# Ten rounded tiles turned by DMA instead of eight, four output buffers instead of three, and a new order of instructions

### Which function is being tuned?

```python
def _fake_quant_lastdim(x):
    s = jnp.max(jnp.abs(x), axis=-1, keepdims=True) / QMAX
    s = jnp.maximum(s, 1e-08)
    return jnp.clip(jnp.round(x / s), -QMAX, QMAX) * s

base = jnp.einsum('btd,od->bto', x, W)
logits = jnp.einsum('btd,ed->bte', x, Wr) + bias[:, None, :]
topw, topi = jax.lax.top_k(logits, 2)          # softmax of the two gives the gates
h = jnp.einsum('btd,erd->bter', x, A)
y = base + 2.0 * jnp.einsum('bter,bte,eor->bto', h, gates, B)
...
h = _layernorm(y, gamma, beta)
h = _dyn_quant_linear(h, w1, b1)               # both operands rounded by _fake_quant_lastdim
h = jax.nn.gelu(h, approximate=False)
h = _dyn_quant_linear(h, w3, b3)
return x + h
```

### What does the change do?

Token 5 of layer 1 and token 4 of layer 2 are turned by DMA instead of TensorE, which takes two calls each of `transpose_q` and `integers` out and puts two each of `narrow_q` and `turn_q` in. The output tiles go through four buffers instead of three. The calls of all five lists are put in another order; no other function is changed.

```diff
-OUT_BUFS = 3
+OUT_BUFS = 4
...
-BY_DMA = ((1, 2, 3, 4), (0, 1, 2, 3))
+BY_DMA = ((1, 2, 3, 4, 5), (0, 1, 2, 3, 4))
...
@@ SyncE (DMA queue)
             load_inputs()
             turn_weight(0, 0)
-            store_steps(0)
             turn_weight(0, 1)
             turn_weight(0, 2)
+            store_steps(0)
+            turn_weight(0, 3)
+            store_steps(1)
             load_row(0)
-            turn_weight(0, 3)
+            turn_q(0, 1)
+            turn_q(0, 2)
             turn_weight(1, 0)
-            turn_q(0, 1)
             turn_weight(1, 1)
-            turn_weight(1, 2)
-            turn_q(0, 2)
-            store_steps(1)
             turn_q(0, 3)
             load_row(1)
+            turn_weight(1, 2)
+            turn_q(0, 4)
             turn_weight(1, 3)
-            turn_q(0, 4)
             turn_q(1, 0)
+            turn_q(0, 5)
             turn_q(1, 1)
             turn_q(1, 2)
+            turn_q(1, 3)
             store(0)
-            turn_q(1, 3)
+            turn_q(1, 4)
             store(1)
@@ GpSimd
             router_sum(4)
-            add_b3(0)
+            router_sum(5)
             rstd_of(0)
-            add_beta(0)
-            router_sum(5)
             rstd_of(1)
             router_sum(6)
+            add_beta(0)
             router_sum(7)
             bias_logits(1)
             add_beta(1)
             rstd_of(2)
+            add_b3(0)
             add_beta(2)
+            gate_h(1)
             rstd_of(3)
-            gate_h(1)
+            add_b3(1)
             add_beta(3)
             add_b1(0)
-            add_b3(1)
-            add_b3(2)
             rstd_of(4)
             add_b1(1)
             rstd_of(5)
             add_b1(2)
+            add_b3(2)
             rstd_of(6)
...
             times_row(0)
             add_x(0)
-            add_b3(5)
             times_row(1)
             add_x(1)
+            add_b3(5)
...
@@ ScalarE, the end of its list
+            gelu(2)
+            round_q(0, 5)
             round_q(1, 1)
-            gelu(2)
+            narrow_q(0, 5)
             narrow_q(1, 1)
-            round_q(0, 5)
             gelu(3)
+            round_q(1, 2)
             variance(7)
-            integers(0, 5)
-            round_q(1, 2)
             round_q(0, 6)
+            narrow_q(1, 2)
             scale_token(0)
-            narrow_q(1, 2)
             gelu(4)
             round_q(1, 3)
             integers(0, 6)
+            narrow_q(1, 3)
             scale_token(1)
             round_q(0, 7)
-            narrow_q(1, 3)
+            round_q(1, 4)
+            integers(0, 7)
             gelu(5)
-            integers(0, 7)
-            round_q(1, 4)
+            narrow_q(1, 4)
             scale_token(2)
+            gelu(6)
             round_q(1, 5)
-            gelu(6)
-            integers(1, 4)
             gelu(7)
             scale_token(3)
...
@@ VectorE, the end of its list
             step_of(1, 7)
-            rescale(1, 4)
             inverse_of(1, 7)
             round_last()
+            rescale(1, 4)
             add_x(4)
...
@@ TensorE, from the third token's base on
             base(2)
             lora(2)
-            transpose_q(0, 0)
-            turn_steps(1)
             base(3)
             lora(3)
-            base(4, range(0, 2))
+            turn_steps(1)
+            base(4, range(0, 3))
+            transpose_q(0, 0)
+            transpose_h(1)
+            base(4, range(3, 4))
             product(0, 0)
-            base(4, range(2, 4))
-            transpose_h(1)
-            base(5, range(0, 3))
+            base(5, range(0, 1))
             lora(4)
+            base(5, range(1, 2))
             product(0, 1)
-            base(5, range(3, 4))
+            base(5, range(2, 4))
             lora(5)
-            base(6, range(0, 2))
             product(0, 2)
-            base(6, range(2, 4))
+            base(6)
             lora(6)
             product(0, 3)
-            base(7)
+            base(7, range(0, 3))
+            product(0, 4)
+            base(7, range(3, 4))
             lora(7)
-            transpose_q(0, 5)
-            product(0, 4)
             product(1, 0)
             product(0, 5)
+            transpose_q(0, 6)
             product(1, 1)
-            transpose_q(0, 6)
             product(0, 6)
             transpose_q(0, 7)
             product(1, 2)
             product(0, 7)
-            transpose_q(1, 4)
             product(1, 3)
             transpose_q(1, 5)
             product(1, 4)
```

More of the change, by code:

```diff
@@ L626, in _ @@
             high_x(2)
+            router_part(0)
             high_x(3)
-            router_part(0)
             router_part(1)
             high_W(0)
+            high_W(1)
             high_x(4)
-            high_W(1)
             router_part(2)
-            high_x(5)
             router_part(3)
             high_W(2)
+            high_W(3)
             exponential(0)
-            high_W(3)
+            high_x(5)
             high_x(6)
@@ L641, in _ @@
             router_part(4)
+            high_h(0)
             high_x(7)
-            high_h(0)
-            round_weight(0, 0)
-            narrow_weight(0, 0)
             router_part(5)
             variance(0)
+            variance(1)
+            round_weight(0, 0)
+            router_part(6)
             round_weight(0, 1)
+            router_part(7)
+            narrow_weight(0, 0)
             narrow_weight(0, 1)
+            copy_steps(0)
             round_weight(0, 2)
-            copy_steps(0)
+            round_weight(0, 3)
@@ L652, in _ @@
             narrow_weight(0, 2)
[L653 to L656, removed]
+            variance(2)
             round_q(0, 0)
+            exponential(1)
+            round_weight(1, 0)
             narrow_weight(0, 3)
-            variance(2)
-            round_weight(1, 0)
-            narrow_weight(1, 0)
             round_weight(1, 1)
             round_q(0, 1)
-            integers(0, 0)
-            exponential(1)
             variance(3)
+            narrow_weight(1, 0)
@@ L667, in _ @@
             round_weight(1, 2)
             copy_steps(1)
-            gelu_table()
             narrow_q(0, 1)
+            integers(0, 0)
+            high_h(1)
+            round_q(0, 2)
+            round_weight(1, 3)
             narrow_weight(1, 1)
[L672 to L675, removed]
             narrow_q(0, 2)
             variance(4)
-            round_weight(1, 3)
+            gelu_table()
             round_q(0, 3)
+            gelu(0)
@@ L680, in _ @@
             narrow_q(0, 3)
+            variance(5)
+            gelu(1)
+            narrow_weight(1, 2)
+            round_q(0, 4)
             narrow_weight(1, 3)
-            variance(5)
+            narrow_q(0, 4)
             round_q(1, 0)
-            gelu(1)
-            round_q(0, 4)
+            variance(6)
             narrow_q(1, 0)
-            narrow_q(0, 4)
-            variance(6)
+            gelu(2)
+            round_q(0, 5)
             round_q(1, 1)
-            gelu(2)
+            narrow_q(0, 5)
@@ L942, in _ @@
             low_W(0)
-            low_x(4)
             weight_amax(0, 0)
             low_W(1)
-            weight_amax(0, 1)
[L947 to L954, removed]
+            low_x(4)
+            sort_logits(0)
+            low_W(2)
+            differ(0)
+            find(0)
+            choose(0)
+            gate(0)
+            low_x(5)
+            low_W(3)
+            low_x(6)
+            weight_amax(0, 1)
+            low_B()
+            low_h(0)
             weight_amax(0, 2)
             weight_amax(0, 3)
+            low_x(7)
             weight_steps(0)
[L958 to L961, removed]
             weight_amax(1, 0)
+            scale_y(0)
             weight_amax(1, 1)
-            scale_y(0)
             weight_amax(1, 2)
+            scale_y(1)
             weight_amax(1, 3)
-            weight_steps(1)
+            sort_logits(1)
             largest(0, 0)
@@ L970, in _ @@
             inverse_of(0, 0)
-            scale_y(1)
-            sort_logits(1)
             find(1)
+            differ(1)
+            weight_steps(1)
             largest(0, 1)
+            choose(1)
+            scale_y(2)
             step_of(0, 1)
             inverse_of(0, 1)
-            differ(1)
-            scale_y(2)
-            choose(1)
             gate(1)
-            scale_y(3)
             largest(0, 2)
             step_of(0, 2)
+            inverse_of(0, 2)
+            scale_y(3)
+            low_h(1)
             rescale(0, 0)
-            inverse_of(0, 2)
-            low_h(1)
             largest(0, 3)
             step_of(0, 3)
-            largest(1, 0)
             inverse_of(0, 3)
@@ L993, in _ @@
             normalise(4)
-            step_of(1, 0)
             largest(0, 4)
-            inverse_of(1, 0)
-            scale_y(5)
             step_of(0, 4)
+            largest(1, 0)
             inverse_of(0, 4)
             rescale(0, 2)
+            largest(1, 1)
```

(92 more changed lines are left out.)

### What does the profiler show before the change?

The page is one execution under the profiler, slowest core; times in us unless marked ns, Lnnn a source line. Parts: engine busy times, 40 slices in busy tenths (PEclk is TensorE's granted clock), DMA queues, the critical chain, the costliest instruction groups (busy, mean ns, idle before and its releaser), DMA issues.

```text
span 75.8 us, 1332 instructions
## 1 busy us (share of the span) xinstructions
PE 64.8 (85%) x359; PEld 45.8 (60%) x362; DVE 57.9 (76%) x159; ACT 57.7 (76%) x117; POOL 49.8 (66%) x70
## 2 busy tenths in 40 slices
PE   2999899999999999999999999999966877757500
PEld 0337799988988978788686586677422322322300
DVE  4034930999997978687775799999699999897970
ACT  4207467995989899999999899986999999953000
POOL 4001992060556259976999988759979999999600
PEclk9999999999999999999999999999999999999995
DMA  0499999999990303374004533553301170331934
GB/s 0 123 345 383 403 391 308 214 294 379 385 365 26 69 4 70 77 192 82 9 0 101 107 70 69 179 102 76 62 0 36 33 208 9 138 138 63 348 147 138
DMA packets 14199, 11.65 MB, mean 154 GB/s; under 512 B 9504, under 2 KB 9768, under 8 KB 14192
## 3 DMA queue, kind: packets, MB, share of 16 engines
q1 hardware_dynamic: 13920, 11.30, 49.0%
q0 software_dynamic: 128, 0.26, 1.8%
q10 hardware_dynamic: 144, 0.00, 0.1%
HBM read 7.36 MB, written 2.10 MB: 125 GB/s over the span
## 4 chain that ended last, share of the span: by engine, by line
PE 52%; POOL 14%; issue 8%; ACT 8%; DVE 7%; DMA 4%; POOLq 2%; DVEq 1%; SPq 0%; ACTq 0%
PE bank_y L1082 27%; POOL o_sb L406 7%; PE bank_z L1094 7%; PE bank_y L1218 5%; DMA out<-o_sb 4%; PE bank_t L1076 4%; PE bank_z L1096 3%; POOL o_sb L413 3%; POOL pre L396 2%; ACT unread L560 2%; POOLq L72 2%; ACT q_mg L590 2%; POOL x_sb L374 2%; DVE amax L849 1%; DVE z1s L902 1%
## 5 line engine op out<-in xcount | busy, mean ns | idle before, releaser
L1082 PE MATMUL bank_y<-WT_hi,xT_hi 128*128 128x512 f32 x32 | 14.1, 441 | 0.0
L1082 PE MATMUL bank_y<-WT_hi,xT_lo 128*128 128x512 f32 x32 | 12.6, 394 | 0.0
L1082 PE MATMUL bank_y<-WT_lo,xT_hi 128*128 128x512 f32 x32 | 12.5, 392 | 0.0
L1198 PE MATMUL bank_z<-wqT,qT 128*128 128x512 bf16 x38 | 9.7, 379 | 1.5 <-ACT qT L599 0.8
L374 POOL TENSOR_TENSOR x_sb<-x_sb,b_b 128x512 f32<-128x512 f32 x8 | 10.1, 1280 | 0.3 <-DMA b_b<-in_L_ffn_b 0.3
L1094 PE MATMUL bank_z<-RT_w,xT_hi 128*128 128x272 f32 x32 | 9.1, 332 | 0.4 <-DVE RT_w L732 0.4
L505 ACT CAST xT_hi<-bank_t 128x512 fp32r<-128x512 f32 x8 | 4.7, 590 | 4.8 <-PE bank_t L1076 4.8
L396 POOL TENSOR_TENSOR pre<-z1s,b_b 128x512 f32<-128x512 f32 x4 | 6.6, 1645 | 1.5 <-DVE z1s L902 1.5
L367 POOL DMA_DIRECT2D B_sb<-in_L_cond_B x4 | 3.7, 931 | 5.7 <-DMA x_sb<-in_x 5.7
L1096 PE MATMUL bank_z<-RT_w,xT_lo 128*128 128x136 f32 x32 | 7.3, 227 | 0.0
L1082 PEld LDWEIGHTS bank_y<-WT_hi,xT_hi 128*128 128x128 f32 x32 | 6.0, 189 | 1.4 <-issue 0.2
(11 more groups left out here) (116 smaller groups left out, 175.9 us busy)
## 6 DMA issues: line engine op xcount, KB each, us to landing
x_sb<-in_x SPq DMA_DIRECT2D x8, 256.0 KB, 5.2
wq_sb<-in_L_ffn_w SPq DMA_DIRECT2D x8, 256.0 KB, 9.9
out<-o_sb SPq DMA_DIRECT2D x7, 256.0 KB, 2.1
W_sb<-in_L_cond_W SPq DMA_DIRECT2D x4, 256.0 KB, 5.2
b_b<-in_L_ffn_b SPq DMA_DIRECT2D x2, 256.0 KB, 11.1
w_row<-w_steps SPq DMA_DIRECT2D x2, 256.0 KB, 3.5
A_sb<-in_L_cond_A SPq DMA_DIRECT2D x1, 256.0 KB, 4.4
B_sb<-in_L_cond_B POOLq DMA_DIRECT2D x4, 64.0 KB, 6.8
```

Of the source, the lines that this page charges most:

```text
L1082: last = nc.tensor.matmul(dst, lhsT=left[a], rhs=right[b], start=start and k == 0, stop=stop and k == 2)
L1198: last = nc.tensor.matmul(bank_of(n, t)[:], lhsT=qT[n][:, t % 2, c, :], rhs=wqT[n][:, c, :], start=c == 0, stop=c == C - 1)
```

### How fast was the old version?

| what | value |
|---|---|
| median of 3 runs | 78.57 us (77.91 to 80.0) |
| the profiled execution | 77.64 us, span 75.8 us |
| TensorE busy | 64.8 us, 85% of the span |
| VectorE, ScalarE busy | 57.9 us, 57.7 us (76% each) |
| GpSimd busy | 49.8 us, 66% |
| DMA, mean over the span | 154 GB/s |
| chain that ended last | TensorE 52%, GpSimd 14%, ScalarE 8%, VectorE 7%, DMA 4% |

### What did the forecast say?

The prediction took the end to be set by two parallel queues, GpSimd's second-layer epilogue and VectorE's last sums waiting for buffers; 0.6 to 0.8 us from buffers within about 0.9 us off 78.57 gave 77.7 us, range 76.4 to 79.2.

### What happened to the run time?

Change in run time: +1.5%.

The changed kernel took 79.44 us (median) against 78.26 us for the kernel before on the same chip: a ratio of 1.0151, 95% interval 1.0108 to 1.0194. It is slower, by about 1.2 us, where 77.7 us had been forecast. The last two ran on another chip, where the kernel before took 78.02 us. Each ratio is to the kernel before on the same chip.

A forecast was written before the change was run, and what follows sets the result against it.

The forecast's parts named there:

- The sum: Whole-kernel forecast: about 0.9 us off 78.57, giving 77.7 us.
- an epilogue that might as well start early as late: GpSimd's second-layer epilogue: start at 56.4 to 57.2 us, against 56.83 before, keeping its 14.6 us length.
- the late turn of token 4: DMA queue: token 4's second turn behind the first output store, its product near 66.2 us instead of 64.91.
- The first half: Slower case, DMA queue: first row of weight steps behind second store of steps; with token 4's turn, 80.1 us.
- The second half: Slower case, DMA queue: token 4's second turn behind first output store; with the late row, 80.1 us.
- The four buffers: Last sums on VectorE: waits for stores one token older, sums starting near 71.9 us, worth 0.6 to 0.8 us.
- The idle of 0.46 us ahead of token 5's sum: VectorE at 69.55 us: read as waiting for the buffer that held token 2; sum to move up about 0.5 us.
- Token 7's variance: Behind token 4's first product on TensorE: some 0.9 us later, little lost, as GpSimd turned to it at 55.72.

The follow-up runs named there:

- The last two: Changed kernel, token 1's turn ahead of the row, both behind the second store: 82.05 us, 1.0485; kernel before, row behind that store: 79.62 us, 1.0194.

### Why was the prediction wrong?

**The main cause.** The change slowed the kernel by 1.5 to 2.5%, and most of that comes from one entry of the in-order DMA queue: the load of the first weight's row of steps (512 rounding steps, copied to every partition) was put behind the store of the second weight's steps. That store waits for ScalarE, so the row went out at 38.12 us and needed 3.4 us to land. Token 0's rescale on VectorE, which multiplies by this row, waited 0.94 us for it and started at 41.55 us where it had started at 38.64; the biases, roundings and copies behind it moved too, until the epilogue of GpSimd started 2.81 us late. With that load alone put back ahead of the store, the row went out at 35.66 us and the rescale no longer waited; 1.67 of the 2.81 us were gone, and the changed kernel went from 1.0248 to 1.0079 of the time before on one chip. With that load put behind that store in the kernel before (the store moved up for it, nothing else), the epilogue came 1.72 us late and that kernel went to 1.0194. With the DMA turn of token 1's tile taken out of the row's way, but the row 2.0 us later still (issued at 40.10), it was 1.0485, so it is the row's lateness that costs, and not what the row holds back. The remaining 1.14 us of the late epilogue belong to the rest of the change.

**The step that failed.** The prediction let GpSimd's epilogue start at 56.4 to 57.2 us, because it followed only TensorE's last base pass, the variance of token 7 and GpSimd's own list, in which two b3 additions stood ahead of it. It started at 59.64 us. That list was itself waiting for VectorE: ahead of the two b3 additions GpSimd adds the first bias to token 3, and for that it needs VectorE's rescale of token 3. This addition began at 51.37 us before and at 54.17 in the changed kernel, after a wait of 1.64 us; it began at 52.49 with the row put back and at 53.09 with the row late in the kernel before, and in all four traces the epilogue started 5.46 to 5.48 us behind it. The path through VectorE's rescales was left out of the forecast, and on it lay the first rescale, which had no idle ahead of it before. The sum had a second weak place: its gain of 0.9 us was made of 0.6 to 0.8 us for the buffers and of an epilogue that might as well start early as late, and it held nothing for the row.

**The way to be slower was named, and given too little weight.** The prediction said that the row would queue behind the second store of steps, priced that and the late turn of token 4 together at 80.1 us, and gave slower by over 2% a chance of 0.19 and 79.2 us as the upper end. Measured were 79.44 us, and 79.8 us when it was run again. The first half was the main cause. The second half was not: the first output store took the queue from 62.90 to 63.47 us, and the turn of token 4 went out at 65.05, so 1.58 us passed between the two in which the store held nothing up. The row's new place could have been priced from the profile before: the second store of steps waits for ScalarE's copy, which ended at 36.84 us there, and a row took 3.5 us to land, so the rescale at 38.64 could not be kept; the two together give 40.3 us at the earliest, by estimate, and with the row moved so in the kernel before it came at 40.37.

**The four buffers were mis-sized.** They were to give 0.6 to 0.8 us. Alone in the kernel before they gave a ratio of 0.9972 (0.9938 to 1.0007), about 0.2 us. The idle of 0.46 us ahead of token 5's sum, read as a wait for a buffer, stayed with three buffers and with four; its row before named VectorE's own rescale, not a store, as what ended it. From the start of that sum to the end of the last one VectorE took 3.86 us in the kernel before; with four buffers it took 3.61 us, there and in the changed kernel alike, so the buffers' part is 0.25 us. In the changed kernel the stretch from the epilogue's start to the end of the last sum was 0.71 us shorter, which is the size forecast, but by luck: the other 0.46 us goes with the new order, and no run took it apart.

**What held.** GpSimd's epilogue kept its length: 14.57 us before, 14.61 after. Two more tiles turned by DMA left ScalarE's busy time where it was (57.7 to 57.4 us). Token 7's variance came later, though by 1.73 us with the row put back (53.73 to 55.46) and not by 0.9, and GpSimd was indeed still at its b3 additions then: they ran from 54.24 to 56.74 us and the variance was read by 56.13.

**What stays open.** With the row put back the kernel is still at 1.0079 (1.0029 to 1.0128) of the time before. In that trace token 3's first-bias addition is 1.12 us late, and the last base pass ends at 54.88 us instead of 53.39; some 0.9 us of the latter is token 4's first product, four matmuls about 0.23 us apart, which the new order puts ahead. Which of the moves costs this rest was not taken apart. Moving the transposes of the second half's gated activations back as well gave 1.0023 (0.9968 to 1.0077), which cannot be told from putting the row back alone. Whether the ten tiles are worth anything by themselves was not tried.

### What carries over to other kernels?

When a transfer moves in an in-order queue, look at what the entry now ahead of it waits for, and add the landing time: the transfer cannot be sooner than that wait, however long its own data have been ready. Compare that time with its first reader, also when the reader sits on an engine that looks unhurried (VectorE was 76% busy here), because everything listed behind the reader stops with it. When you forecast where a list of one engine will stand, ask what each entry in it waits for: here GpSimd's epilogue was set by a bias addition that waited for VectorE. A gap ahead of an instruction is not a buffer wait because a buffer could explain it; taking the buffer wait away by itself tells.

### What did the runs show of the hardware?

A transfer whose data are ready waits in SyncE's list behind one whose data are not. In the changed kernel the store of the second weight's steps went out at 37.81 us, once ScalarE's copy was there, and the row 0.31 us after it, at 38.12. With the two entries swapped, the row went out at 35.66 us, although the data it needed were the same. The Trainium skill, DMA: Bandwidth & Descriptors, "Anatomy of one DMA — SWDGE (gpsimd) path", says that DMA engines do not wait on semaphores and that any such wait happens on the issuing sequencer before dispatch; the issue times here agree, with those 2.46 us.

VectorE and GpSimd lengthen each other. The same VectorE normalisation took 0.74 us at 47.77 in the kernel before and 1.80 us in the changed one, where the new order had put a b3 addition beside it on GpSimd (timeline of the changed kernel):

```profile
50.01 1.29 POOL L376 TENSOR_TENSOR x_sb<-x_sb,b_b 128x512 f32<-128x512 f32 x1
...
50.05 1.80 DVE L890 SCALAR_TENSOR_TENSOR ln<-ln,rstd,beta_b 128x512 f32<-128x512 f32 x1
```

With the row put back and the transposes of the gated activations moved back as well, the normalisation began first, at 49.39 us, and took 0.75 us; there it was the GpSimd addition that took 1.78 us (at 49.50). In these traces the one that began later paid. The Trainium skill, GPSIMD Engine Reference, "Specifications", says that GpSimd's interfaces to SBUF are shared with VectorE, with contention where a VectorE instruction has two SBUF inputs; the normalisation has two (`ln` and `beta_b`), and the trace agrees. The normalisation of the token before it met a bias addition of GpSimd in the same way and took 1.70 us instead of 0.75. Both stand on the chain that ended last, so a part of what the late row cost may have come through such meetings; what they cost in the end was not tried by itself.
